# Graph layers by one-hot matmuls: only the chunk that crosses a tile boundary is multiplied twice

## The edit

- TensorE multiplies each chunk of a two-tile group once, into the sum of the tile in which the chunk begins. The bank is worked out with registers from the number `k` of the chunk that crosses the boundary; chunk `k` alone is multiplied a second time, as whole float32, for the upper tile. VectorE makes one upper one-hot in place of four.
- On TensorE the whole chunks (2 and 3) come first, behind the wait for the gather; the waits for the split parts come after them. The upper tile's bank is opened at the head of a two-tile group.
- In a step of ScalarE the root of the normalisation comes first, and the copy of the tile's sum last.
- VectorE's notes on the ranges, behind the count, now hold four rows for each group (lowest and highest tile, number of the crossing chunk, a flag for groups that don't fit the scheme), and ScalarE makes the float copy of the destinations.

```diff
-                            pe.wait_ge(hi_made, n + (s + 1))
-                            pe.wait_ge(lo_made, pieces_done + ((s + 1) * PAIRED + HI_BANKS))
-                            add_chunks(lo, s, onehot, whole_hot, s % SPLIT, range(CHUNKS - 1))
+                            pe.wait_ge(gathered[s], m)
...
                             with pe.If(hi > lo):
-                                add_chunks(lo, s, onehot, whole_hot, s % SPLIT, range(CHUNKS - 1, CHUNKS))
-                                finish(lo)
+                                open_next(lo)
+                                k = pe.value_load(ranges[0:1, bass.ds(3 * GROUPS + i * SLOTS + s, 1)], min_val=0,
+                                                  max_val=CHUNKS - 1)
+                                for c in range(PAIRED, CHUNKS):
+                                    add_chunk(bank_of(lo, k, c), s, c)
+                                split_made()
+                                add_chunk(pe.snap(lo % SUMS), s, 0)
+                                for c in range(1, PAIRED):
+                                    add_chunk(bank_of(lo, k, c), s, c)
+                                close(lo)
                                 v = pe.snap(pe.snap(met_two) + 1)
                                 pe.reg_mov(met_two, v)
-                                pe.wait_ge(onehot_next_made, v)
-                                last = add_chunks(hi, s, onehot_next, whole_hot_next, s % NEXTS, range(CHUNKS))
-                                last.then_inc(split_free, 1)
+                                pe.wait_ge(straddle_hot_made, v)
+                                pe.matmul(agg_ps[:, bass.ds(hi % SUMS, 1), :], straddle_hot[:, s % NEXTS, :],
+                                          rows[:, s, bass.ds(k * D, D)], start=False, stop=False).then_inc(split_free, 1)
                             with pe.Else():
-                                add_chunks(lo, s, onehot, whole_hot, s % SPLIT, range(CHUNKS - 1, CHUNKS)).then_inc(split_free, 1)
+                                bank = pe.snap(lo % SUMS)
+                                for c in range(PAIRED, CHUNKS):
+                                    add_chunk(bank, s, c)
+                                split_made()
+                                for c in range(PAIRED):
+                                    last = add_chunk(bank, s, c)
+                                last.then_inc(split_free, 1)
...
+                def bank_of(t, k, c):
+
+                    pe.reg_alu(past[c], k, c, ALU.subtract)
+                    pe.reg_alu(past[c], past[c], 31, ALU.logical_shift_right)
+                    return pe.snap((t + pe.snap(past[c], min_val=0, max_val=1)) % SUMS)
...
                 def step(t):
-                    with act.If(t > 0):
-                        take_turned(back(act, t, 1))
-                    act.nop()
-                    take_sums(t)
                     if normed:
                         with act.If(t > 2):
                             take_root(back(act, t, 3))
                         act.nop()
+                    with act.If(t > 0):
+                        take_turned(back(act, t, 1))
+                    act.nop()
...
+                    take_sums(t)
...
-            link(dve.tensor_reduce(group_range[0:GROWS, 0, :], dst_g[0:GROWS], AX.X, ALU.min))
-            link(dve.tensor_reduce(group_range[0:GROWS, 1, :], dst_g[0:GROWS], AX.X, ALU.max))
-            dve.tensor_scalar(range_i[0:GROWS], group_range[0:GROWS], 7, None, ALU.arith_shift_right)\
-               .then_inc(raw_made, 1)
-            dve.tensor_copy(dst_rel[:, :], dst_c)
+            dst_chunks = dst_g[0:GROWS].rearrange("p a (c e) -> p (a c) e", e=P)
+            link(dve.tensor_reduce(chunk_range[:, 0, :], dst_chunks, AX.X, ALU.min))
+            link(dve.tensor_reduce(chunk_range[:, 1, :], dst_chunks, AX.X, ALU.max))
...
+            link(dve.tensor_reduce(group_notes[:, 2, :], ends_over, AX.X, ALU.add))
+            dve.tensor_reduce(group_notes[:, 3, :], mixed[:, :, 0:CHUNKS - 1], AX.X, ALU.max).then_inc(raw_made, 1)
```

More of the change, by code:

```diff
@@ L45, in gnn_program @@
     LAST = TILES - 1
-    NUMBERS = 3 * GROUPS + 1
-    FIRST = SPLIT * PAIRED * D * 2 + (SPLIT + NEXTS) * CHUNKS * P
+    NUMBERS = 4 * GROUPS + 1
+    FIRST = SPLIT * PAIRED * D * 2 + SPLIT * CHUNKS * P + NEXTS * P
     assert n_nodes % P and GROUPS > SLOTS
@@ L52, in gnn_program @@
     table = [nc.dram_tensor(f"table{n}", (ROWS, D), fp32, kind="Internal").ap() for n in range(3)]
-    raw_dram = nc.dram_tensor("raw_ranges", (2, GROUPS), i32, kind="Internal").ap()
+    raw_dram = nc.dram_tensor("raw_ranges", (4, GROUPS), fp32, kind="Internal").ap()
     range_dram = nc.dram_tensor("ranges_dram", (1, NUMBERS), i32, kind="Internal").ap()
@@ L75, in gnn_program @@
         onehot = sb("onehot", [P, SPLIT, PAIRED, P], fp32r)
-        onehot_next = sb("onehot_next", [P, NEXTS, PAIRED, P], fp32r)
         whole_hot = sb("whole_hot", [P, SPLIT, CHUNKS - PAIRED, P], fp32)
-        whole_hot_next = sb("whole_hot_next", [P, NEXTS, CHUNKS - PAIRED, P], fp32)
+        straddle_hot = sb("straddle_hot", [P, NEXTS, P], fp32)
         weight_a = sb("weight_a", [P, KD, D], fp32)
@@ L130, in gnn_program, with small @@
         assert at[0] <= FIRST
-        raw_i = notes[:, 0:2 * GROUPS].bitcast(i32)
-        raw_f = notes[:, 2 * GROUPS:4 * GROUPS]
+        raw_f = notes[:, 0:4 * GROUPS]
         assert NUMBERS <= 2 * D
-        group_range = pair[:, 0, 0:2 * HALVES].bitcast(i32).rearrange("p (m a) -> p m a", m=2)
-        range_i = pair[:, 1, 0:2 * HALVES].bitcast(i32).rearrange("p (m a) -> p m a", m=2)
+        pair_flat = pair[:, :, :].rearrange("p a f -> p (a f)")
+        WIDE = HALVES * CHUNKS
+        def small(at, width):
+            return pair_flat[0:GROWS, at * WIDE:at * WIDE + width]
+        chunk_range = small(0, 2 * WIDE).bitcast(i32).rearrange("p (m a) -> p m a", m=2)
+        chunk_tile_i = small(2, 2 * WIDE).bitcast(i32).rearrange("p (m a) -> p m a", m=2)
+        chunk_tile = small(4, 2 * WIDE).rearrange("p (m a c) -> p m a c", m=2, c=CHUNKS)
+        ends_over = small(6, WIDE).rearrange("p (a c) -> p a c", c=CHUNKS)
+        begins_over = small(7, WIDE).rearrange("p (a c) -> p a c", c=CHUNKS)
+        mixed = small(8, WIDE).rearrange("p (a c) -> p a c", c=CHUNKS)
+        group_notes = small(9, 4 * HALVES).rearrange("p (m a) -> p m a", m=4)
         masked_f = notes[:, 4 * GROUPS:4 * GROUPS + NUMBERS]
-        masked_i = pair[:, :, :].rearrange("p a f -> p (a f)")[0:1, 0:NUMBERS].bitcast(i32)
+        masked_i = pair_flat[0:1, 0:NUMBERS].bitcast(i32)
         steps_f = bias[0:1, 0:GROUPS]
@@ L143, in gnn_program @@
         keep = rstd[0:1, 2:3]
-        lo_all = agg_sb[:, 0:GROUPS + 1]
-        lo_raw = aggT[:, 0:GROUPS + 1].bitcast(i32)
+        lo_all = agg_sb[:, 0:2 * GROUPS + 1]
+        lo_raw = aggT[:, 0:2 * GROUPS + 1].bitcast(i32)
+        later = spread[:, :, :].rearrange("p n c -> p (n c)").bitcast(fp32)[:, 0:GROUPS]
         agg_ps = pb("agg_ps", [P, SUMS, D])
@@ L168, in gnn_program @@
         digits_made = sem("digits_made")
+        targets_made = sem("targets_made")
         node_hot_made = sem("node_hot_made")
@@ L197, in gnn_program @@
         mine_loaded = [sem(f"mine_loaded{n}") for n in range(3)]
-        onehot_next_made = sem("onehot_next_made")
+        straddle_hot_made = sem("straddle_hot_made")
         turned = [sem(f"turned{n}") for n in range(3)]
@@ L292, in _ @@
             sp.wait_ge(raw_made, 1)
-            sp.dma_start(raw_dram.rearrange("m (a p) -> p m a", p=GROWS), range_i[0:GROWS],
+            sp.dma_start(raw_dram.rearrange("m (a p) -> p m a", p=GROWS), group_notes,
                          allow_slow_non_contiguous=True).then_inc(raw_stored, 16)
             sp.wait_ge(raw_stored, 16)
-            sp.dma_start(raw_i, raw_dram.rearrange("m (o g) -> o (m g)", o=1)).then_inc(raw_loaded, 16)
+            sp.dma_start(raw_f, raw_dram.rearrange("m (o g) -> o (m g)", o=1)).then_inc(raw_loaded, 16)
             sp.wait_ge(masked_made, 1)
@@ L304, in _ @@
               .then_inc(lo_loaded, 16)
-            sp.dma_start(lo_raw[:, GROUPS:GROUPS + 1], range_dram[0:1, NUMBERS - 1:NUMBERS].to_broadcast([P, 1]))\
+            sp.dma_start(lo_raw[:, GROUPS:2 * GROUPS + 1], range_dram[0:1, 3 * GROUPS:NUMBERS].to_broadcast([P, GROUPS + 1]))\
               .then_inc(lo_loaded, 16)
@@ L371, in _ @@
             act.activation(std[:, 0:1], eps[:, 0:1], ACT.Sqrt)
+            act.wait_ge(edges_loaded, 16)
+            act.activation(dst_rel[:, :], dst_c, ACT.Copy).then_inc(targets_made, 1)
             act.wait_ge(degree_made, 1)
@@ L587, in _ @@
             dve.wait_ge(group_rows_loaded, 16)
-            link(dve.tensor_reduce(group_range[0:GROWS, 0, :], dst_g[0:GROWS], AX.X, ALU.min))
-            link(dve.tensor_reduce(group_range[0:GROWS, 1, :], dst_g[0:GROWS], AX.X, ALU.max))
```

(70 more changed lines are left out.)

## The program it belongs to

```python
def _gcn_layer(x, W, b, src, dst, n_nodes):          # twice, with relu
    h = x @ W
    deg = jax.ops.segment_sum(ones, dst, num_segments=n_nodes) + SELF_LOOP_W
    dinv = jnp.where(deg > 0, jax.lax.rsqrt(deg), 0.0)
    norm = dinv[src] * dinv[dst]
    agg = jax.ops.segment_sum(h[src] * norm[:, None], dst, num_segments=n_nodes)
    return agg + h * (SELF_LOOP_W * dinv * dinv)[:, None] + b
...
x = _layernorm(x + gcn(x), axis=-1)                  # two gcn layers
agg = jax.ops.segment_sum((x @ W_l.T + b_l)[src], dst, num_segments=N_NODES)
x = _layernorm(x + agg / jnp.maximum(deg, 1.0)[:, None] + x @ W_r.T, axis=-1)
```

## Baseline

| what | value |
|---|---|
| median of three executions | 3402.6 us |
| the profiled execution's own time | 3400.64 us |
| its span in the profile | 3398.6 us |
| TensorE matmul busy | 3148.9 us (93%), 9820 matmuls |
| VectorE, ScalarE busy | 1785.3 us (53%), 1657.9 us (49%) |
| GpSimd busy | 2376.9 us (70%), 2496 gathers of 949 ns mean |
| idle time ahead of the gathers | 964.3 us |
| DMA, mean over the span | 230 GB/s |
| first gather starts | 140.97 us |
| TensorE's mean granted clock | 0.981 of full speed |

### Its profile

How to read it: one execution, slowest core, us unless ns; L and a number is a source line. 1 busy time by engine, 2 the same in 40 slices (tenths; PEclk the granted TensorE clock), 3 DMA queues, 4 the chain that set the end, 5 groups by cost and what they waited for, 6 DMA issues and landing times.

```text
span 3398.6 us, 70103 instructions
## 1 busy us (share of the span) xinstructions
PE 3148.9 (93%) x9820; PEld 1694.5 (50%) x9821; DVE 1785.3 (53%) x5065; ACT 1657.9 (49%) x2513; POOL 2376.9 (70%) x2508
## 2 busy tenths in 40 slices
PE   8399999999999979999999989978999999999999
PEld 8244444444444435454445445534555555555554
DVE  8644444444444435555555555544555555555554
ACT  0144555555545434555545555534555555555554
POOL 0277777777777757777777777747777777777772
PEclk9999999999999989999999999989999999999999
DMA  4777777777777767888887888857777777777773
GB/s 162 278 226 234 235 235 235 235 235 236 235 234 236 226 189 238 245 256 249 249 248 243 248 248 249 250 187 222 230 236 235 231 238 231 232 229 232 227 222 110
DMA packets 357061, 783.24 MB, mean 230 GB/s; under 512 B 137457, under 2 KB 137586, under 8 KB 356296
## 3 DMA queue, kind: packets, MB, share of 16 engines
q0 software_dynamic: 199680, 654.47, 63.8%
q10 hardware_dynamic: 55824, 102.78, 8.6%
q1 hardware_dynamic: 100792, 19.61, 3.0%
HBM read 725.26 MB, written 51.38 MB: 229 GB/s over the span
## 4 chain that ended last, share of the span: by engine, by line
PE 49%; POOL 28%; issue 14%; DMA 4%; ACT 2%; ACTq 1%; DVE 1%; POOLq 1%; DVEq 0%; PEldq 0%
POOL rows L361 28%; PE agg_ps L916 20%; PE prod_ps L861 8%; PE agg_ps L913 6%; PE agg_ps L914 5%; PE prod_ps L865 5%; DMA rows<-table,src_slot 3%; PE turn_ps L833 2%; PE turn_ps L877 1%; ACT part_hi L509 1%; PE agg_ps L885 1%; PE turn_ps L875 1%; DMA table<-rows 1%; PE agg_ps L895 0%; ACT hi_ps L506 0%
## 5 line engine op out<-in xcount | busy, mean ns | idle before, releaser
L361 POOL DMA_INDIRECT rows<-table,src_slot x2496 | 2369.8, 949 | 964.3 <-issue 926.2
L506 ACT ACTIVATE hi_ps<-rows 128x512 fp32r<-128x512 f32 x1248 | 707.3, 593 | 1266.8 <-DMA rows<-table,src_slot 837.8
L916 PE MATMUL agg_ps<-rows,whole_hot 128*128 128x512 f32 x2496 | 1201.0, 604 | 0.0
L767 DVE TENSOR_TENSOR part_lo<-rows,hi_ps 128x512 fp32r<-128x512 f32 x1248 | 800.9, 681 | 640.0 <-ACT hi_ps L506 638.5
L913 PE MATMUL agg_ps<-part_hi,onehot 128*128 128x512 f32 x1248 | 661.0, 530 | 173.9 <-ACT part_hi L509 156.0
L916 PEld LDWEIGHTS agg_ps<-rows,whole_hot 128*128 128x128 f32 x2496 | 482.5, 193 | 368.6 <-issue 312.1
L509 ACT ACTIVATE part_hi<-rows 128x1024 fp32r<-128x1024 f32 x624 | 649.5, 1041 | 0.0
L761 DVE TENSOR_SCALAR onehot<-window,dst_rel 128x128 fp32r<-128x128 bf16 x1248 | 318.6, 307 | 602.6 <-issue 492.5
L914 PE MATMUL agg_ps<-part_lo,onehot 128*128 128x512 f32 x1248 | 499.9, 401 | 0.0
L913 PEld LDWEIGHTS agg_ps<-part_hi,onehot 128*128 128x128 f32 x1248 | 239.1, 192 | 407.1 <-issue 378.5
L761 DVE TENSOR_SCALAR whole_hot<-window,dst_rel 128x128 f32<-128x128 bf16 x1248 | 316.3, 304 | 0.0
(11 more groups left out here) (112 smaller groups left out, 1835.6 us busy)
## 6 DMA issues: line engine op xcount, KB each, us to landing
rows<-table,src_slot POOLq DMA_INDIRECT x2496, 3.8
mine<-table ACTq DMA_DIRECT2D x147, 256.0 KB, 4.4
table<-z ACTq DMA_DIRECT2D x98, 256.0 KB, 4.2
pair<-x_rows ACTq DMA_DIRECT2D x49, 256.0 KB
y_rows<-z ACTq DMA_DIRECT2D x49, 256.0 KB
src_slot<-src_cols SPq DMA_DIRECT2D x632, 2.0 KB, 3.2
rows<-x_rows SPq DMA_DIRECT2D x3, 2048.0 KB, 19.9
table<-rows ACTq DMA_DIRECT2D x3, 2048.0 KB, 15.6
```

The source lines that it names most:

```text
L361: pool.indirect_dma_start(rows[:, s, c * D:(c + 1) * D], None, table[layer], bass.IndirectOffsetOnAxis(ap=src_slot[:, s, c:c + 1], axis=0))\
L506: act.activation(hi_ps[:, (s * PAIRED + c) % HI_BANKS, :], rows[:, s, c * D:(c + 1) * D], ACT.Copy).then_inc(hi_ps_made, 1)
L767: dve.tensor_tensor(part_lo[:, s % SPLIT, c * D:(c + 1) * D], rows[:, s, c * D:(c + 1) * D], hi_ps[:, (s * PAIRED + c) % HI_BANKS, :], ALU ...
L916: last = pe.matmul(to, hot, rows[:, s, c * D:(c + 1) * D], start=False, stop=False)
```

## A guess before measuring

GpSimd's gathers were taken to set the pace of most of the run, though TensorE is busiest. Layer 2 -18 us, tail -18, layer ends -4, notes +0.5 summed to -40 us: 3363 us, range 3347 to 3381 us.

## Measured

Change in run time: +0.53%.

The changed kernel takes 3420.2 us (median of five executions, 3416.3 to 3422.91) against 3402.09 us for the kernel before in the same comparison: a ratio of 1.0053, with a 95% interval of 1.0041 to 1.0064. It is slower, by 18 us. The profiled executions are 3400.64 us before and 3417.98 us after; their spans are 3398.6 and 3416.0 us.

The account below looks back on a forecast made before the run.

Parts of the forecast that it names:

- GpSimd's gathers pace layers 0 and 1, and little is to be gained there.: Layers 0 and 1: 832 gathers a layer take 1043 us, waiting for nothing; TensorE, busy 968 us, keeps up.
- About 130 us less TensorE work in a layer, so that TensorE falls to about 910 us in layer 2, keeps up with the gathers there, and layer 2 gets 18 us shorter.: Layer 2: about 2.7 us saved a two-tile group; TensorE falls to about 910 of 1043 us: -18 us.
- The 56 us behind the last gather shrink to about 38 us.: Tail behind layer 2's last gather: TensorE's backlog goes, leaving about 38 us: -18 us.
- 1 to 2 us saved at each of the three layer ends by whole chunks first.: Three layer ends: whole chunks ahead of the split save 1 to 2 us each: -4 us.
- The longer notes cost 0.5 us ahead of the first gather.: Ahead of the first gather: longer notes behind the count add about 0.5 us.
- Slower if register work, the load and the early wait for a bank stall TensorE by 3 us beyond the gain in each two-tile group.: TensorE's 144 two-tile groups: stalls make gathers wait; 3 us lost beyond the gain gives about 3425 us; chance 0.05 slower.

## Looking back

### Why the prediction was wrong

**The main cause.** After the change TensorE in the last layer is paced, from one weight product to the next, by its own loads, register operations and branches, and no longer by its matmuls. Multiplying only the crossing chunk twice takes matmuls out of the two-tile groups and puts a load of the chunk's number and bank arithmetic in. With one load of packed tile numbers (and a few register operations) in place of two loads at the head of each group, the kernel took 3358.7 us in place of 3420.2; with the chunk's number made a constant, 3359.1 us; with one more, unused load in each group, 3676.3 us.

From start to start, a tile of four groups (33 of 44 tiles of layer 2 with one two-tile group each, 34 of 45 with one load less; the other 11 have five) took TensorE 21.41 us (median) with every chunk of a two-tile group multiplied twice, 21.57 us after the change, and 19.88 us with one load less. A tile of five groups took 24.05, 25.21 and 23.47 us. So the stream took all of the gain back, and 33 x 0.16 + 11 x 1.16 = 18 us more. Gathers at their own pace need 4 x 5.01 = 20.04 us for four groups, and relieving the stream put TensorE just under them.

The stream itself is in the trace: loads, register operations and branches stand there with their durations, as rows PEldq of a line of the program. Between the first and the last gather of layer 2 they add up to 490 us before the change, 571 us after it, 497 us with one load less and 692 us with one load more. It is not more code to fetch: the queue that the page calls instruction (q14) moved 752 packets, 6.16 MB, in each of these kernels. A load of the tile number before the change, and the load of `k` and the bank arithmetic after it:

```profile
engine op xcount: duration ns min/median/max, first and last start us, forms
L229 PEldq TENSOR_LOAD <-ranges x624: 296/305/959, 146.3 to 3368.9; - x156
...
L989 PEldq TENSOR_LOAD <-ranges x144: 297/300/314, 173.8 to 3367.8; - x144
L950 PEldq FUSED_REGOPS  x432: 252/255/264, 174.5 to 3369.7; - x144
```

Where no two of these instructions lie more than 0.2 us apart, the time from the first load of a group to that of the next shows the length of the stream (medians, layer 2), beside the time of the group's matmuls from start to start without idle time (for the two-tile group after the change as measured with one load less):

| kernel | plain group: stream | plain group: matmuls | two-tile group: stream | two-tile group: matmuls |
|---|---|---|---|---|
| before | 3.28 us | 2.65 us | 3.98 us | 5.73 us |
| after | 3.32 us | 2.65 us | 6.20 us | 3.74 us |
| one load less | 2.78 us | 2.65 us | 5.68 us | 3.74 us |

A plain group's stream was longer than its matmuls before the change too. The two-tile group next to it covered that: 3.28 + 3.98 = 7.26 us of stream against 2.65 + 5.73 = 8.38 us of matmuls. After the change the two need 9.52 us of stream against 6.39 us of matmuls. With one load less it is 8.46 us, still more than the matmuls, yet the idle "issue" time ahead of the whole chunks in layer 2 fell from 57.4 to 12.9 us; that the stream's lead from behind the weight products makes up the rest is inferred.

The Trainium skill, page Perfetto Trace Analysis, section Sequencer Loop, says that an engine's sequencer pushes engine instructions into a queue and starts control instructions itself. The trace agrees: behind the long weight products no gap was seen, and behind the short remains of the two-tile groups 0.85 and 0.37 us. During the first of the two, TensorE's sequencer was between a load that began at 3079.29 us and a branch that ended at 3080.83 us, and the matmul followed at 3081.04 us.

**Step by step.**

- *GpSimd's gathers pace layers 0 and 1, and little is to be gained there.* Right: 832 gathers take 1042 to 1043 us before and after.
- *About 130 us less TensorE work in a layer, so that TensorE falls to about 910 us in layer 2, keeps up with the gathers there, and layer 2 gets 18 us shorter.* This is the step that failed. Layer 2 got 21 us longer. First, the saving was read from busy times, which overlap: from start to start eight recorded matmuls, as the second multiplication had them, take 2.64 us and the two put back 0.86 us, so the saving was 1.8 us a group and 85 us a layer, not 2.7 and 130 (with one load less, TensorE was busy 996 of 1042 us in layer 2, not 910). Second, and decisive, TensorE's time was taken to be its matmuls' time, and the added control work stood at nothing in the sum. It was 2.2 us in a two-tile group (3.98 to 6.20 us), or 107 us in the layer's 48. TensorE's lack of idle time in layer 2 before the change did not show how near its stream was; the rows of its sequencer in the same trace did.
- *The 56 us behind the last gather shrink to about 38 us.* They stayed, at 57.97 us, for the same cause: TensorE was still behind when the gathers ended. With one load less they are 34.7 us.
- *1 to 2 us saved at each of the three layer ends by whole chunks first.* Right for two: with only the order changed in the kernel before, GpSimd's waits ahead of layers 1 and 2 fell by 1.6 and 1.4 us. The time behind the last gather stayed, at 57.5 us.
- *The longer notes cost 0.5 us ahead of the first gather.* The first gather started 1.7 us later (142.67 against 140.97 us), and at 143.0 to 143.4 us in the other kernels with these notes; with the order alone changed it started at 141.64 us, so a part of this is scatter.
- *Slower if register work, the load and the early wait for a bank stall TensorE by 3 us beyond the gain in each two-tile group.* The mechanism was named, and given a chance of 0.05, but its sum does not come out: 3 us in each of the 48 groups of layer 2, where TensorE was busy 1040 of 1061 us, would be 144 us and not the 22 us that were forecast for it. The measured loss beyond the gain was 0.16 us in a tile of four groups and 1.16 us in a tile of five. Of its three parts, the early wait for the bank is not what costs: with it kept and the load and bank arithmetic gone, layer 2's gathers took 1041.5 us.

The predicted 3363 us is near what the same scheme takes once the stream is relieved, 3358.7 us, with layer 2 at the gathers' pace and the short tail: the arithmetic of the gathers held, and the stream was missing from it. That 85 us of saving did where 130 were reckoned with is luck: the gathers set the pace as soon as TensorE saves enough.

**What stays open.** Of the 2.2 us that the two-tile branch added to the stream, the load of the number with its address and checks takes 0.78 us (median of the 144 in the trace), and bank arithmetic and addresses that depend on the number the rest, about 1.4 us; no run took out only one of the two. With ScalarE's old order put back in the changed kernel the time was 3437.1 us, though TensorE's own code is the same: its loads in layer 2 took 17.7 us longer in all (155.1 against 137.4 us), 41 of them over 0.4 us. What lengthens a load there was not found.

### What to carry to other kernels

Where loops load their addresses and branch on data, count the instruction stream of each engine beside its busy time: removing engine work also removes the cover behind which loads, register operations and branches run. An engine that shows no idle time says nothing about how long its stream is. The trace's records of its sequencer do (the rows PEldq of a line, here), and adding one unused load to each round shows whether the stream sets the time. Pack numbers that are loaded together into one word, as here, where one load in place of two turned a change that lost 0.5% into one that gains 1.3%.

### What the hardware showed that was not expected

One load of a number from on-chip memory into a register took 0.30 us on TensorE's sequencer (median of 624), and 0.75 us with the register operations and the check behind it. One such unused load lengthened a plain group on TensorE from 3.28 to 4.10 us (medians), 0.8 us, nearly a third of the group's matmul time of 2.65 us; over layer 2 it came to 155 / 208 = 0.75 us for a group. Some loads took up to 1.1 us, many more of them after a mere change of ScalarE's order (41 of 449 over 0.4 us, against 2).

The page's busy rows don't show such instructions: TensorE's busy share fell from 87% to 82% with the added load while 256 us were added to the time, and all that points to it on the page is "issue" ahead of the first matmul of a group. The Trainium skill, page Perfetto Trace Analysis, section Identifying the Most-Contended Engine, holds matmul busy time to be no good measure of how near to its peak TensorE works. The trace agrees: a matmul of a whole chunk is recorded with 0.59 us, but the next one starts 0.43 us after it, so that the 3.6 us of busy time of a second multiplication stand for eight recorded matmuls that take 2.64 us from start to start.
